# Sort of 100,000 edges: one-hot tiles in bf16 with columns innermost, fields in three exact bf16 parts, rows as weights

## The edit

The row one-hot, the column one-hot and the product become bf16 tiles whose innermost axis is the column of the group; the one-hots are compared against tables that ScalarE writes once. The two fields are split in three bf16 parts whose sum is exact (ScalarE rounds, VectorE subtracts), and the product is made for each part. In the matmul the row one-hot is now the stationary operand and the 144 values the moving one, so that the sum comes out with rows on partitions; VectorE adds the three parts from PSUM straight into `rec`, one group later. The transpose on TensorE and both of ScalarE's copies are gone, `rec` has four buffers for two, and `to_row` comes in two pieces for four.

```diff
+            ROW_PIECES, PARTS, RECS, STATS_PER, XN_FROM, XN_PER = 2, 3, 4, 7, 9, 2
...
-            src_i = here("src_i", [P, EJ], I32)
-            dst_i = here("dst_i", [P, EJ], I32)
+            ends_i = here("ends_i", [P, 2, EJ], I32)
+            src_i, dst_i = ends_i[:, 0, :], ends_i[:, 1, :]
             fields = here("fields", [P, 2, EJ])
             code, w_e = fields[:, 0, :], fields[:, 1, :]
-            tile_b = here("tile_b", [P, EJ], BF16)
+            part_mid = here("part_mid", [P, 2, EJ], BF16)
+            tile_b = part_mid[:, 0, :]
...
-            base_hi, base_lo = (of[:].bitcast(BF16)[:, 0:EJ] for of in (src_i, dst_i))
+            base_hi, base_lo = (of.bitcast(BF16)[:, 0:EJ] for of in (src_i, dst_i))
+            part_hi, part_lo = here("part_hi", [P, 2, EJ], BF16), ends_i[:].bitcast(BF16)[:, :, EJ:2 * EJ]
+            parts = part_hi[:], part_mid[:], part_lo
...
-            slot_i, row_i, high_i, column_i = (here(w, [P, 2, GC], I32) for w in ("slot_i", "row_i", "high_i", "column_i"))
-            to_row = here("to_row", [P, 2, GC, P])
-            to_column = here("to_column", [P, 2, GC, SLOT_C], BF16)
-            value = here("value", [P, 2, GC, 2, SLOT_C])
-            across = here("across", [2 * SLOT_C, 2, P])
-            rec = here("rec", [P, 2, RUNS_D, RUN, 2])
+            slot_i, high_i = here("slot_i", [P, 2, GC], I32), here("high_i", [P, 2, GC], I32)
+            at_i, at_b = here("at_i", [P, 2, 2, GC], I32), here("at_b", [P, 2, 2, GC], BF16)
+            row_i, column_i = at_i[:, 0, :, :], at_i[:, 1, :, :]
+            row_b, column_b = at_b[:, 0, :, :], at_b[:, 1, :, :]
+            row_table = here("row_table", [P, P, GC // ROW_PIECES], BF16)
+            column_table = here("column_table", [P, SLOT_C, GC], BF16)
+            slot_rows = row_table[0:6 * SLOT_COLUMNS].rearrange("p r j -> p (r j)").bitcast(I32)[:, 0:P]
+            to_row = here("to_row", [P, 2, P, GC], BF16)
+            to_column = here("to_column", [P, 2, SLOT_C, GC], BF16)
+            value = here("value", [P, 2, PARTS, 2, SLOT_C, GC], BF16)
+            rec = here("rec", [P, RECS, RUNS_D, RUN, 2])
...
-                return psum[0:2 * SLOT_C, 5 + u, 0:P]
+                return psum[:, 5 + u, 0:PARTS * 2 * SLOT_C]
...
-                            rec[:, g % 2, d, :, :].rearrange("p i f -> p (i f)"), None).then_inc(scattered[g % 2], 16)
+                            rec[:, g % RECS, d, :, :].rearrange("p i f -> p (i f)"), None).then_inc(scattered[g % 2], 16)
...
                 s(dve.scalar_tensor_tensor(code[0:EP, :], dst_i[0:EP, :], float(P), src_i[0:EP, :], ALU.mult, ALU.add))
+                dve.engine_nop().then_inc(fields_left, 1)
...
+                dve.wait_ge(parts_made, HIGH_PARTS)
+                dve.tensor_tensor(fields[0:EP], fields[0:EP], part_hi[0:EP], ALU.subtract).then_inc(fields_left, 1)
+                dve.wait_ge(parts_made, MIDDLE_PARTS)
+                dve.wait_ge(fields_left, 2)
+                s(dve.tensor_tensor(part_lo[0:EP], fields[0:EP], part_mid[0:EP], ALU.subtract))
...
+                def keep_records(g):
+                    dve.wait_ge(permuted, g + 1)
+                    if g >= RECS:
+                        dve.wait_ge(scattered[g % 2], 16 * RUNS_D * ((g - RECS) // 2 + 1))
+                    dve.tensor_reduce(rec[:, g % RECS, :, :, :].rearrange("p d i f -> p f (d i)"),
+                                      sums_of(g % 2).rearrange("p (k f c) -> p f c k", k=PARTS, f=2), AX.X, ALU.add).then_inc(rec_kept, 1)
+
                 for g in range(NG):
                     u = g % 2
                     if u == 0:
...
                         dve.tensor_scalar(row_i[0:EP], slot_i[0:EP], 3, P - 1, ALU.logical_shift_right, ALU.bitwise_and)
                         s(dve.tensor_scalar(high_i[0:EP], slot_i[0:EP], 7, 3 * RUN, ALU.logical_shift_right, ALU.bitwise_and))
                         s(dve.scalar_tensor_tensor(column_i[0:EP], slot_i[0:EP], RUN - 1, high_i[0:EP], ALU.bitwise_and, ALU.bitwise_or))
-                        s(dve.tensor_tensor(to_column[0:EP].rearrange("p u j c -> p (u j) c"),
-                                            column_i[0:EP].rearrange("p u j -> p (u j)").unsqueeze(2).to_broadcast([EP, 2 * GC, SLOT_C]),
-                                            columns[0:EP, 0:SLOT_C].unsqueeze(1).to_broadcast([EP, 2 * GC, SLOT_C]), ALU.is_equal))
+                        s(dve.tensor_copy(at_b[0:EP], at_i[0:EP]))
+                        for v in range(2):
+                            ins = dve.tensor_tensor(to_column[0:EP, v], column_b[0:EP, v, :].unsqueeze(1).to_broadcast([EP, SLOT_C, GC]),
+                                                    column_table[0:EP], ALU.is_equal)
+                        s(ins)
                     if g >= 2:
                         dve.wait_ge(permuted, g - 1)
-                    dve.tensor_tensor(value[0:EP, u, :, :, :].rearrange("p j f c -> p f j c"),
-                                      to_column[0:EP, u, :, :].unsqueeze(1).to_broadcast([EP, 2, GC, SLOT_C]),
-                                      fields[0:EP, :, g * GC:(g + 1) * GC].unsqueeze(3).to_broadcast([EP, 2, GC, SLOT_C]), ALU.mult)
+                    shape = [EP, 2, SLOT_C, GC]
+                    for k in range(PARTS):
+                        dve.tensor_tensor(value[0:EP, u, k], to_column[0:EP, u].unsqueeze(1).to_broadcast(shape),
+                                          parts[k][0:EP, :, g * GC:(g + 1) * GC].unsqueeze(2).to_broadcast(shape), ALU.mult)
                     for q in range(ROW_PIECES):
                         of = slice(q * GC // ROW_PIECES, (q + 1) * GC // ROW_PIECES)
-                        shape = [EP, GC // ROW_PIECES, P]
-                        dve.tensor_tensor(to_row[0:EP, u, of, :], row_i[0:EP, u, of].unsqueeze(2).to_broadcast(shape),
-                                          columns[0:EP, :].unsqueeze(1).to_broadcast(shape), ALU.is_equal).then_inc(to_row_ready, 1)
+                        dve.tensor_tensor(to_row[0:EP, u, :, of], row_b[0:EP, u, of].unsqueeze(1).to_broadcast([EP, P, GC // ROW_PIECES]),
+                                          row_table[0:EP], ALU.is_equal).then_inc(to_row_ready, 1)
+                    if g >= 1:
+                        keep_records(g - 1)
...
+                keep_records(NG - 1)
                 order_slots()
 
             @block.scalar
             def _(act):
+                act.wait_ge(consts_done, 1)
+                act.copy(row_table[:], columns[:].unsqueeze(2).to_broadcast([P, P, GC // ROW_PIECES])).then_inc(parts_made, 1)
+                act.copy(column_table[:], columns[:, 0:SLOT_C].unsqueeze(2).to_broadcast([P, SLOT_C, GC])).then_inc(parts_made, 1)
+                act.wait_ge(fields_left, 1)
+                act.copy(part_hi[0:EP], fields[0:EP]).then_inc(parts_made, 1)
+                act.wait_ge(fields_left, 2)
+                act.copy(part_mid[0:EP], fields[0:EP]).then_inc(parts_made, 1)
...
-                    act.copy(across[:, g % 2, :], sums_of(g % 2)).then_inc(across_kept, 1)
-                    act.wait_ge(turned, g + 1)
-                    if g >= 2:
-                        act.wait_ge(scattered[g % 2], 16 * RUNS_D * (g // 2))
-                    act.copy(rec[:, g % 2, :, :, :].rearrange("p d i f -> p f (d i)"),
-                             psum[:, 4, 0:2 * SLOT_C].rearrange("p (f c) -> p f c", f=2)).then_inc(rec_kept, 1)
...
-                def turn(g):
-                    pe.wait_ge(across_kept, g + 1)
-                    if g >= 1:
-                        pe.wait_ge(rec_kept, g)
-                    pe.transpose(psum[:, 4, 0:2 * SLOT_C], across[:, g % 2, :], ident[0:2 * SLOT_C, 0:2 * SLOT_C]).then_inc(turned, 1)
...
-                        pe.wait_ge(across_kept, g - 1)
+                        pe.wait_ge(rec_kept, g - 1)
                     for j in range(GC):
                         if j % (GC // ROW_PIECES) == 0:
                             pe.wait_ge(to_row_ready, ROW_PIECES * g + j * ROW_PIECES // GC + 1)
-                        ins = pe.matmul(sums_of(u), value[0:EP, u, j, :, :].rearrange("p f c -> p (f c)"), to_row[0:EP, u, j, :],
+                        ins = pe.matmul(sums_of(u), to_row[0:EP, u, :, j], value[0:EP, u, :, :, :, j].rearrange("p k f c -> p (k f c)"),
                                         start=j == 0, stop=j == GC - 1)
                     ins.then_inc(permuted, 1)
                     if g % EG == 0 and g // EG + 1 < NG // EG:
                         edges_of(g // EG + 1)
-                    if g >= 1:
-                        turn(g - 1)
-                turn(NG - 1)
...
```

More of the change, by code:

```diff
@@ L229, in build @@
             earlier = here("earlier", [P, BLK])
-            ranker, ranker_f = here("ranker", [P, P], BF16), here("ranker_f", [P, P])
+            ranker = here("ranker", [P, P], BF16)
             ones_b = here("ones_b", [P, 1], BF16)
@@ L248, in build @@
             chunk_of_slot = here("chunk_of_slot", [P, SLOT_COLUMNS])
```

(15 more changed lines are left out.)

## What the kernel has to compute

```python
x = x + L0_gnn(layernorm(x), stack([src, dst]), edge_weight, ...)
x = x + L0_ffn(layernorm(x)[None], ...)[0]
x = x + L1_gnn(layernorm(x), src, dst, edge_weight, ...)
x = x + L1_ffn(layernorm(x)[None], ...)[0]
# in L0_gnn, with row, col = src, dst (100000 edges):
gathered = A_values[:, None] * h[col]
agg = jax.ops.segment_sum(gathered, row, num_segments=A_shape)
```

## The kernel as it stood

| what | value |
|---|---|
| median of 3 runs | 3935.41 us (3935.17 to 3948.16) |
| profiled execution | 3940.2 us, span 3938.3 us |
| PE, DVE, ACT, POOL busy, whole span | 2658.6, 2585.8, 1026.9, 2204.4 us |
| PE, DVE, ACT, POOL busy from 85 to 383 us (the sort's groups, 298 us) | 235.83, 273.37, 40.01, 145.65 us |
| granted TensorE clock: 0 to 85, 85 to 383, 383 to 3938 us | 1.00, 0.93, 0.81 |

### One profiled run, no edit

The page is one execution under the profiler, slowest core; times in us unless marked ns, Lnnn a source line. Parts: engine busy times, 40 slices in busy tenths (PEclk is TensorE's granted clock), DMA queues, the critical chain, the costliest instruction groups (busy, mean ns, idle before and its releaser), DMA issues. The chain is left out here.

```text
span 3938.3 us, 55756 instructions
## 1 busy us (share of the span) xinstructions
PE 2658.6 (68%) x15261; PEld 2254.0 (57%) x15261; DVE 2585.8 (66%) x6594; ACT 1026.9 (26%) x2122; POOL 2204.4 (56%) x2147
## 2 busy tenths in 40 slices
PE   6886455444445444789946666665666657999998
PEld 5675343334334344689934444444544537999998
DVE  6996554455445455876836666666666677888886
ACT  0110000000000000557501111110111127888886
POOL 0454566666666665235555666666666613666665
PEclk9998677777777777799967777777787767999999
DMA  3011333333333332000133333333333335777775
GB/s 88 18 44 43 104 91 90 87 91 91 91 87 91 89 90 71 11 1 22 51 91 86 97 96 91 95 96 95 91 94 95 93 95 161 217 216 212 212 218 148
DMA packets 164681, 389.02 MB, mean 99 GB/s; under 512 B 46379, under 2 KB 95604, under 8 KB 151021
## 3 DMA queue, kind: packets, MB, share of 16 engines
q0 software_dynamic: 99072, 233.49, 22.0%
q1 hardware_dynamic: 65389, 152.94, 11.4%
HBM read 343.97 MB, written 42.98 MB: 98 GB/s over the span
## 5 line engine op out<-in xcount | busy, mean ns | idle before, releaser
L1085 POOL DMA_INDIRECT g_got<-table,e_source x1568 | 1495.6, 954 | 865.8 <-issue 441.8
L1111 DVE TENSOR_TENSOR A<-A,psum 128x256 f32 x1664 | 697.7, 419 | 870.5 <-remote 538.2
L1178 PE MATMUL psum<-g_got,g_route 128*128 x3328 | 1031.4, 472 | 139.7 <-DMA g_got<-table,e_source 78.9
L1178 PEld LDWEIGHTS psum<-g_got,g_route 128*128 128x128 f32 x3328 | 770.7, 240 | 325.2 <-issue 195.1
L782 PE MATMUL psum<-ident,g_rows 128*128 128x128 f32 x208 | 64.6, 410 | 688.9 <-ACT A L830 439.0
L1094 DVE TENSOR_SCALAR g_route<-columns,e_local,e_weight 128x128 f32<-128x128 f32 x1664 | 472.7, 362 | 16.9 <-issue 12.4
L782 PEld LDWEIGHTS psum<-ident,g_rows 128*128 128x128 f32 x208 | 31.0, 196 | 729.4 <-ACT A L830 544.0
L830 ACT COPY A<-psum 128x256 f32 x52 | 19.4, 372 | 1010.1 <-DVE node_stats L818 615.8
L368 POOL DMA_INDIRECT records<-rec,place x120 | 145.6, 1214 | 228.8 <-ACT rec L580 125.2
L142 PE MATMUL psum<-e_xt_hi,e_w_hi 128*128 128x256 f32 x832 | 238.8, 287 | 5.2 <-issue 5.0
L1608 POOL TENSOR_TENSOR f_ht_lo<-f_ht,f_ht_hi 128x512 fp32r<-128x512 f32 x100 | 133.0, 1332 | 185.2 <-ACT f_ht_hi L1547 177.2
(11 more groups left out here) (419 smaller groups left out, 5450.0 us busy)
## 6 DMA issues: line engine op xcount, KB each, us to landing
e_w<-in_m_w SPq DMA_DIRECT2D x104, 1024.0 KB, 5.1
g_got<-table,e_source POOLq DMA_INDIRECT x1568
expert_table<-g_normal SPq DMA_DIRECT2D x52, 128.0 KB
table<-xn SPq DMA_DIRECT2D x49, 128.0 KB
X<-in_x SPq DMA_DIRECT2D x1, 6144.0 KB
table<-f_ring SPq DMA_DIRECT2D x24, 256.0 KB, 2.1
out<-X SPq DMA_DIRECT2D x1, 6144.0 KB
f_w<-in_f_w SPq DMA_DIRECT2D x2, 1024.0 KB, 5.3
```

The lines of the kernel that those rows point to most:

```text
L1085: pool.indirect_dma_start(got[:, c % RING, :], None, rows, bass.IndirectOffsetOnAxis(ap=source[:, c:c + 1].bitcast(U32), axis=0)).then_inc ...
L1111: dve.tensor_tensor(to, to, sums_of(c), ALU.add).then_inc(added, 1)
L1178: ins = pe.matmul(sums_of(c), route[:, c % (GB + GSEM), :], row(got, at[j % GSEM]), start=True, stop=True)
```

## Timing with the edit

New time over old: 1.003, so close to no change.

The kernel after takes 3954.28 us (median of 34 runs, 3944.86 to 3976.43), the kernel before 3941.77 us in as many runs (3931.88 to 3964.41). The ratio is 1.003, with a 95% interval of 1.002 to 1.004: slower, by 12.5 us, a difference that is clear of the noise but well under 2%. The profiled execution took 3953.7 us. Times within the sort (when the records are read back, how long a product takes) are from one profiled execution of each kernel.

A forecast was written before the change was run, and what follows sets the result against it. The prediction took the scatter chain to take over from VectorE as the sort's bound, at 6.6 to 6.9 us a group. It expected 10 us from the chain's pace and 4 us from the first scatter, and predicted 3920 us, 3890 to 3952.

The forecast's parts named there:

- VectorE and the scatters would still set the pace: In the sort: VectorE would need some 5.8 us a group, the scatter chain takes over with 6.6 to 6.9 us.
- the strongest way to the other side: Sort's products: TensorE's 40-byte stride; over 0.35 us per load plus product, a group takes over 7.5 us, kernel about 3975 us.
- the fp32 products: TensorE in the sort: 4.54 us a group of two-pass fp32 products, which become single bf16 ones.
- VectorE's sizes: Sort, per group: row one-hots 3.3 to 1.65 us, column one-hot 0.58 to 0.4, three products about 0.65 each, parts' sum 0.3.
- the 0.9 that the prediction wrote: VectorE in the sort: net about 0.9 us less per group, 35 us over 40 groups.
- The split of the fields: On VectorE in the sort: two passes, hidden behind a wait for the bases.
- The first scatter: GpSimd in the sort: no longer waits for the turn behind the second group, 4 us gained.
- VectorE's gain: In the sort: 35 us over 40 groups, not all to be had because the scatter chain takes over.
- 14 us from the scatters' pace and start: GpSimd's scatters in the sort: 10 us gained from their pace and 4 us from the first scatter.

## Afterwards

### Why the prediction was wrong

**The outcome and its main cause.** The prediction was 3920 us (3890 to 3952), 15 below the 3935 of the kernel before as it then stood, and faster at a chance of 0.42. The kernel takes 3954 us, and the change costs 12.5 us (ratio 1.003, interval 1.002 to 1.004). That lies within 0.5% of the time before, which had a chance of 0.40, but on the other side than the mechanism foretold. The main cause is the step of the moving operand, the one that streams through TensorE past the stationary weights. TensorE reads the 144 values of a column 40 bytes apart, and then takes 1.84 ns a column, 0.264 us a product, at full and at half clock alike. With the values read from consecutive addresses (which makes the records wrong, but changes nothing else of the sort's work), a product took 0.130 us at half clock and 0.076 us at full clock, and the sort handed over its records at 373.5 us for 397.2 (383.4 in the kernel before). With the weights read consecutively instead, it stayed at 0.263 us. With all of the computation kept and the step cut to 8 bytes, the kernel was level with the one before (ratio 1.0003, interval 0.9988 to 1.0017). The lower clock and the work that stands behind the last sum had their part in the loss as well; both are below.

**The step that failed.** The prediction took it that VectorE and the scatters would still set the pace and that TensorE would drop out. It did name the 40-byte step as the strongest way to the other side, but set the price at which it would hurt too high, over 0.35 us a product. At 0.264 us TensorE already needs, for two groups, 10.6 us of products, 3.5 of ranking and 0.7 of spreading edges (2.03 us in 7 of 20 pairs): 14.8 us by these durations, whose ends overlap the next start, and 14.4 us by the pace measured over the 20 pairs. The pace before was 13.4, and VectorE's own work is less now. The prediction missed two things there. It took the fp32 products (4.54 us a group at the full clock) as a cost that would fall, and they rose to 5.3. And it said nothing of the other matmuls, as if they kept their old durations: the four ranking matmuls of a pair of groups went from 1.85 to 3.51 us, because the granted clock from 85 to 350 us fell from 0.97 to 0.58, that is mostly to 1.2 from 2.4 GHz. It first fell at about 86.5 us, after TensorE had worked 5.8 us on the ranking of the first groups and while it waited 3.1 us for the first one-hot; the kernel before waited 2.65 us at the same place and kept 1.00. So two terms were mis-sized, +1.5 us a pair of groups in the products and +2.0 us in the ranking and spreading (the transposes that are gone give back 0.5), and together they make TensorE the bound. By an estimate from these rows it takes both: with the step kept but the full clock back, TensorE would need 10.6, 1.85 and 0.4 us, 12.8 us a pair, less than the old pace of 13.4. No run had the step at the full clock throughout, so the clock's part is worked out and not shown by a run.

**Was the price of a product the clock's doing?** No. In the kernel after nine products fall into 2 us at a granted clock of 1.00 and nine at 0.50, and with consecutive values the product took half the time at a clock that was hardly higher (0.67 for 0.58). The clock's share is in the ranking and spreading matmuls. Why it fell was not isolated: it stayed at 0.66 with consecutive operands too, where TensorE was busy for 150 of 265 us, and at 0.58 in the kernel after where it was busy for 258.

**What the price follows.** With the step varied in one kernel, a product of 144 columns took 0.08 to 0.13 us (clock-bound) at 4 bytes, 0.144 us at 8 bytes at either clock, 0.265 at 16, 0.270 at 32 and 0.264 at 40. The Trainium skill, "SBUF — State Buffer", in "Door 1: The DMA port swizzle", says that the memory has lines of 16 bytes, that two or more accesses to a line are needed for the full rate, and that one may therefore step 8 bf16 for free. The edge between 8 and 16 bytes agrees with the lines; the last figure doesn't: 8 bf16 (16 bytes) already cost the full 1.84 ns a column. And two accesses to a line are not enough at the full clock: a step of 8 bytes took 0.144 us in a group that ran for the most part at a granted clock of 1.00, where consecutive values took 0.076. A copy on ScalarE that read these values at the 40-byte step paid about the same, 5.36 us for 2880 elements, 1.86 ns each; that its step is the reason was not tested.

**Where it ends.** The loss at the end is not the pace alone. The last scatter is issued 4.0 us later than before (384.2 for 380.2), yet the records are read back 13.9 us later. Before, GpSimd's last issue came 24 us after TensorE's last product, and the ordering of the slots with its trip through DRAM hid behind it. With TensorE as the bound that lag is 9 us: the ordering starts when the last group is summed, at 375.6 us, and ends the stage 21.6 us later. The prediction had not asked who finishes last. Before, the records were read back 3.15 us after the last issue; by that measure the scatters alone would have had them at 387.4 us, so that about 4 of the 13.9 us are the later scatters and 10 the ordering (an estimate). The kernel in which ScalarE packed the values shows the same: its last scatter was issued at 378.7 us, 1.5 us earlier than before, and its records were read back at 393.2 us. The ordering needs nothing from the last sum (before, it started at 351.1 us, ahead of TensorE's last product) and waits for it only by the order of VectorE's program; ahead of it, it could have started 4.9 us earlier, when VectorE began to wait for the last products (an estimate, not tried).

**What held, and one sum that didn't.** VectorE's sizes: 1280 bf16 elements in 817 ns (forecast 1.65 us a group for the row one-hots, 1.63 measured), 650 ns a part (0.65 forecast), 405 ns for a group's column one-hot (0.4), 304 ns for the sum of parts (0.3). Their sum was added up wrongly: 1.65 and 0.18 us less, 0.8 and 0.3 us more make 0.7 us a group less, not the 0.9 that the prediction wrote, and so 29 us over 40 groups, not 35. Measured, VectorE's busy time per group went from 6.6 to 5.9 us (197.2 and 164.0 of the 200 us from 100 to 300 us, at a pace of 13.4 and 14.4 us for two groups). The forecast doesn't rest on this, as it let the scatters set the pace. The split of the fields was two passes of 1.8 us and ended before the bases came, with 4.1 us still to wait. The first scatter came 4.4 us earlier (94.39 for 98.76; 4 forecast). That VectorE's gain would not be had in full was right too: with consecutive values the sort ended 10 us earlier than before.

**What of the gain, had the step been small?** The prediction had 14 us from the scatters' pace and start. With consecutive values 10 us came; with the step of 8 bytes and six products a group nothing, the records being read back at 384.1 us. There, 16 of GpSimd's 120 scatter issues took over 1.9 us, against 3 before (31 and 8 us over issues of 1 us), and stretched until VectorE's run of two-operand instructions was over (3.89 us from 217.97, VectorE's run over at 221.01; 4.02 us from 341.76, run over at 344.93). The Trainium skill, "SBUF — State Buffer", in "Who interferes with whom", says that a VectorE instruction with two SBUF inputs contends with a GpSimd instruction that reads SBUF, and adds, as an inference, that the writing of DMA descriptors on GpSimd doesn't suffer from it. The trace agrees with the first in when the long issues end, and not with the second: these issues are indirect DMAs, and they are held. That this alone ate the gain was argued from the times, not tested by a run: landing times of the scatters vary as well, from 1.9 us to over 5.

### What to carry to other kernels

A layout that puts the index of the loop innermost so that VectorE can pack bf16 gives TensorE a moving operand with a step: keep that step at 8 bytes or less, by blocks of four columns innermost, while the stationary operand may be stepped (40 bytes cost at most 0.005 us a product here). At the full clock even 8 bytes cost nearly the double of consecutive values, and here the smaller step took the loss away but gave no gain. Before taking an engine off the list of bounds, price its whole round at half clock, the matmuls that the change doesn't touch included. And ask which chain finishes last: what hid behind its lag comes out when another one takes the lead.

### What the runs showed of the hardware that was not expected

- The moving operand's rate falls with the step up to 16 bytes and then no more: 1.0 ns a column at 8 bytes, 1.84 ns at 16, 1.88 at 32, 1.84 at 40, whatever the clock (0.58 ns at 4 bytes at full clock, 0.9 at half). A step of 8 bytes thus costs next to nothing at half clock and nearly the double at full clock.
- The stationary operand at a step of 40 bytes cost next to nothing beside this: 10.53 us for 40 products with it consecutive, 10.58 us without; with consecutive values 0.130 us for 0.128 at half clock and 0.076 for 0.07 at full clock.
- The granted clock fell to 0.58 in a stretch where TensorE was busy for 258 of 265 us by the trace, and had been 0.97 where it was busy for 229.
- ScalarE's copy at a step of 40 bytes took 1.86 ns an element, against 0.95 ns for the 1600 consecutive elements of the fields (1.52 us). The two copies differ in more than the step, so that the step is the likely reason and not a shown one.
- GpSimd's issue of a scatter, 0.97 us by itself, lasted up to 5.03 us in the kernel before and 4.4 us after when VectorE worked without a gap on instructions with two operands in SBUF, and ended 0.83 to 0.86 us after the run of products and one-hots did in all ten cases over 1.9 us in these two kernels.
